# Scan of a spiral recurrence: neighbour terms split before the transposition, loaded tiles of one stage copied by ScalarE

## The edit

Before, each neighbour sum was formed in full on VectorE (a product over a window of seven, a reduction, and a product for the ring's own predecessor) and put three times into the columns that are turned; the rows for the rounded part and for what rounding lost were made after the turn, by ScalarE and VectorE. After, the terms of the sums stay apart, four for each group and kind: VectorE multiplies them with their coefficients, writes their rounded values twice and the lost part once into the columns, all ahead of the turn; each term has its own row after the turn, and the product with v_sel adds the terms. One copy by ScalarE then makes the rows ready. These sums now come ahead of the output update of the tile before in VectorE's order. In the stage of two groups, ScalarE copies the loaded tile to PSUM in place of TensorE's product by the identity, and TensorE adds two filler products per tile. In the stages of three and four groups TensorE's hand-over stays ahead of the add; in the others it goes behind it. The filler per tile in the stage of one group goes from eight products to seven.

```diff
-WIN = 7
+WIN = 4
...
+TERMS = (V_ROWS + 1) * WIN
+OWN_AT, IN_AT, BIAS_AT = 0, 64, 124
...
+def by_act(c):
+
+    return live(SEQ[c][0]) == 2
+
+
+def handed(c, who):
+
+    return sum(by_act(i) == who for i in range(c + 1))
...
+    j = part_i % IN_AT
+    term = (j < 3 * TERMS) & (part_i < BIAS_AT)
+    bias_hi, bias_lo = part_i == BIAS_AT, part_i == BIAS_AT + 1
     for i in range(V_ROWS):
-        sel[:, i] = ((part_i < 3 * B) & (part_i % B == i)) | (part_i == 3 * B) | (part_i == 3 * B + 1)
-    sel[:, V_ROWS] = part_i == 3 * B
-    sel[:, V_ROWS + 1] = part_i == 3 * B + 1
+        sel[:, i] = (term & (j % TERMS // WIN == i)) | bias_hi | bias_lo
+    sel[:, V_ROWS:] = np.stack([term & (j // TERMS != 1), term & (j // TERMS == 1), bias_hi, bias_lo,
+                                bias_hi | bias_lo], 1)
...
-                        sp.wait_ge(passed, c - PRE_SLOTS + 1)
+                        back = c - PRE_SLOTS
+                        sp.wait_ge(copied if by_act(back) else passed, handed(back, by_act(back)))
...
                 act.activation(psum[:, c % BANKS, :], psum[:, c % BANKS, :], ACT.Tanh).then_inc(th_ready, 1)
+                ahead = c + AHEAD
+                if ahead < TILES and by_act(ahead):
+                    act.wait_ge(pre_in[ahead % PRE_SLOTS], 16 * (ahead // PRE_SLOTS + 1))
+                    act.wait_ge(y_ready, ahead - BANKS + 1)
+                    act.activation(psum[:, ahead % BANKS, :], pre_t[:, ahead % PRE_SLOTS, :],
+                                   ACT.Copy).then_inc(copied, 1)
                 for part, level in HIGH_ROWS_AT.get(c, ()):
-
-                    n = S_COUNT[part, level]
-                    act.wait_ge(s_turned, n)
-                    act.activation(s_rows[0:96, part, :], psum[0:96, BANKS + part, 0:P], ACT.Copy).then_inc(hi_row, 1)
+                    act.wait_ge(s_turned, S_COUNT[part, level])
+                    act.activation(s_rows[0:BIAS_AT, part, :], psum[0:BIAS_AT, BANKS + part, 0:P],
+                                   ACT.Copy).then_inc(s_ready, 1)
...
-            own_ops, in_ops = 0, 0
-
-            def blocks(ap, i, n):
-                return ap[:, 0:3 * B].rearrange("p (k n) -> p k n", k=3)[:, :, i:i + n]
-
-            def thrice(ap, n):
-                return ap.rearrange("p (o n) -> p o n", o=1).broadcast_to([P, 3, n])
+            term_ops = 0
 
             def neighbours(part, level, c):
 
-                nonlocal own_ops, in_ops
+                nonlocal term_ops
                 g0, g1 = groups_of(part, level + 1)
-                n = g1 - g0
-                at_in, at_own = AT_IN[part, level], AT_OWN[part, level]
+                n = (g1 - g0 + 1) * WIN
+                at = COEF_AT[part, level]
+                by_kind = terms[part].rearrange("p (k n) -> p k n", k=2)
                 dve.wait_ge(y_ready, c + 1)
-                dve.tensor_tensor(win[part][:, 0:n + 1, :], hist[:, g0:g1 + 1, level + 1:level + 1 + WIN],
-                                  coef_in_sb[:, at_in:at_in + (n + 1) * WIN].rearrange("p (g w) -> p g w", w=WIN),
-                                  ALU.mult).then_inc(win_ready, 1)
-                dve.tensor_tensor(blocks(own[part], 0, n),
-                                  thrice(hist[:, g0:g1, PAD + level:PAD + level + 1].rearrange("p g o -> p (g o)"), n),
-                                  thrice(coef_own_sb[:, at_own:at_own + n], n), ALU.mult).then_inc(own_ready, 1)
-                own_ops += 1
-                dve.wait_ge(win_ready, S_COUNT[part, level])
-                dve.tensor_reduce(blocks(inner[part], 0, n + 1),
-                                  win[part][:, 0:n + 1, :].rearrange("p (o g) w -> p o g w", o=1).broadcast_to(
-                                      [P, 3, n + 1, WIN]), axis=AX.X, op=ALU.add).then_inc(in_ready, 1)
-                in_ops += 1
+
+                dve.tensor_tensor(by_kind[:, :, 0:n].rearrange("p k (g w) -> p k g w", w=WIN),
+                                  hist[:, g0:g1 + 1, level + 1:level + 8:2].rearrange(
+                                      "p (o g) w -> p o g w", o=1).broadcast_to([P, 2, g1 - g0 + 1, WIN]),
+                                  coef_sb[:, at:at + 2 * n].rearrange("p (k g w) -> p k g w", k=2, w=WIN),
+                                  ALU.mult).then_inc(terms_ready, 1)
+                term_ops += 1
                 if level % 8 == WRAP_LEVEL:
+
                     g, q = wrap_of(level)
                     if part_of(level + 1, g) == part:
                         body = level // 8
-                        dve.wait_ge(own_ready, own_ops)
-                        dve.scalar_tensor_tensor(out=blocks(own[part], g - g0, 1),
-                                                 in0=thrice(hist[:, g, PAD:PAD + 1], 1),
-                                                 scalar=wrap_sb[:, 0, body:body + 1],
-                                                 in1=blocks(own[part], g - g0, 1), op0=ALU.mult,
-                                                 op1=ALU.add).then_inc(own_ready, 1)
-                        own_ops += 1
-                        s = g if q else g + 1
-                        dve.wait_ge(in_ready, in_ops)
-                        dve.scalar_tensor_tensor(out=blocks(inner[part], s - g0, 1),
-                                                 in0=thrice(hist[:, s, PAD:PAD + 1], 1),
-                                                 scalar=wrap_sb[:, 1, body:body + 1],
-                                                 in1=blocks(inner[part], s - g0, 1), op0=ALU.mult,
-                                                 op1=ALU.add).then_inc(in_ready, 1)
-                        in_ops += 1
-                assert (own_ops, in_ops) == SUMS_DONE[part, level]
-
-            def sum_rows(part, level):
-                turned = psum[:, BANKS + part, 0:P]
-                n = S_COUNT[part, level]
-                dve.wait_ge(hi_row, n)
-                dve.tensor_tensor(s_rows[64:96, part, :], turned[64:96, :],
-                                  s_rows[64:96, part, :].bitcast(f32), ALU.subtract).then_inc(s_ready, 1)
+                        dve.wait_ge(terms_ready, term_ops)
+                        for kind, of in ((0, g), (1, g if q else g + 1)):
+                            to = by_kind[:, kind, (of - g0) * WIN:(of - g0) * WIN + 1]
+                            dve.scalar_tensor_tensor(out=to, in0=hist[:, of, PAD:PAD + 1],
+                                                     scalar=wrap_sb[:, kind, body:body + 1], in1=to, op0=ALU.mult,
+                                                     op1=ALU.add).then_inc(terms_ready, 1)
+                        term_ops += 2
+
+                dve.wait_ge(terms_ready, term_ops)
+                rows = columns[part].rearrange("p (k n) -> p k n", n=IN_AT)[:, 0:3:2, 0:3 * TERMS].rearrange(
+                    "p k (r n) -> p k r n", r=3)
+                dve.tensor_copy(rows[:, :, 0:2, 0:n].bitcast(f32r),
+                                by_kind[:, :, 0:n].rearrange("p k (o n) -> p k o n", o=1).broadcast_to(
+                                    [P, 2, 2, n])).then_inc(split_ready, 1)
+                done = 2 * S_COUNT[part, level]
+                dve.wait_ge(split_ready, done - 1)
+                dve.tensor_tensor(rows[:, :, 2, 0:n].bitcast(f32r), by_kind[:, :, 0:n], rows[:, :, 0, 0:n],
+                                  ALU.subtract).then_inc(split_ready, 1)
 
             for c in range(TILES):
                 dot(c)
+                for part, level in NEIGHBOURS_AT.get(c, ()):
+                    neighbours(part, level, c)
                 if c:
                     finish(c - 1)
-                for part, level in SUM_ROWS_AT.get(c, ()):
-                    sum_rows(part, level)
-                for part, level in NEIGHBOURS_AT.get(c, ()):
-                    neighbours(part, level, c)
-                for part, level in SUM_ROWS_NOW.get(c, ()):
-                    sum_rows(part, level)
             finish(TILES - 1)
...
+                if by_act(c):
+                    pe.wait_ge(copied, handed(c, True))
                 if level and c:
                     pe.wait_ge(s_ready, 1 + S_COUNT[part, level - 1])
                 pe.matmul(psum[:, c % BANKS, :], s_rows[:, part, :], v_sel[:, row, :], start=False,
-                          stop=True).then_inc(pre_ready, 1)
+                          stop=True, skip_group_check=by_act(c)).then_inc(pre_ready, 1)
 
             def turn(part, level):
-                a, b = own[part], inner[part]
-                t = psum[0:96, BANKS + part, 0:P]
-                own_n, in_n = SUMS_DONE[part, level]
-                pe.wait_ge(own_ready, own_n)
-                pe.wait_ge(in_ready, in_n)
-
-                pe.matmul(t, a, ident[:, :], start=True, stop=False)
-                pe.matmul(t, b[:, 0:3 * B], shift_sb[:, 0, :], start=False, stop=False)
-                pe.matmul(t, b[:, 1:3 * B + 1], shift_sb[:, 1, :], start=False, stop=True).then_inc(s_turned, 1)
-
```

(135 more changed lines are left out.)

## The computation

```python
h = relu(x)                                            # x: 32 x 56 x 56 x 256, f32
h = depthwise_3x3_dilated_2(h) + dw_bias
h = h @ pw_kernel + pw_bias                            # 256 -> 256
g = h * inv + (beta - moving_mean * inv)               # batch norm by stored moments
# then one scan over all 3136 points of the 56 x 56 grid, in a spiral from the centre:
def step(g, point):
    local = g[:, point, :]
    neigh = mean of g at the 2 to 4 grid neighbours (updated ones where the spiral has passed)
    u = concat(local, neigh)                           # 512
    y = tanh(u @ w1 + b1) @ w2 + b2                    # hidden 512, one number per image
    g[:, point, :] = local + y * w_y                   # rank one update
```

## Where the time went without the edit

| what | value |
|---|---|
| median of 3 runs | 4911.14 us (4906.23 to 4913.1) |
| profiled execution, its own time | 4917.09 us |
| its span in the profile | 4915.3 us |
| TensorE busy in the span | 4548.0 us (93%) |
| VectorE busy | 4007.8 us (82%) |
| ScalarE busy | 2524.1 us (51%) |
| chain that ended last | PE 69%, ACT 9%, DVE 9%, issue 8%, DMA 4% |
| DMA, mean over the span | 170 GB/s |

### Profiler output for the unedited kernel

How to read it: one execution, slowest core, us unless ns; L and a number is a source line. 1 busy time by engine, 2 the same in 40 slices (tenths; PEclk the granted TensorE clock), 3 DMA queues, 4 the chain that set the end, 5 groups by cost and what they waited for, 6 DMA issues and landing times.

```text
span 4915.3 us, 62803 instructions
## 1 busy us (share of the span) xinstructions
PE 4548.0 (93%) x19641; PEld 3325.6 (68%) x19641; DVE 4007.8 (82%) x6101; ACT 2524.1 (51%) x4459; POOL 3448.7 (70%) x2480
## 2 busy tenths in 40 slices
PE   4999999999999999999999999988888888887888
PEld 3788878888788887888888878744444444444445
DVE  7888888888886888888888888288888888877753
ACT  4566656666656565666666655433444444333321
POOL 2888888888887888888888888566666655554332
PEclk8999999999999999999999999999999999999999
DMA  4444444444444444444444442499999988876531
GB/s 100 128 137 133 136 131 139 131 136 130 141 130 138 129 136 133 133 138 133 138 131 136 132 138 106 174 310 297 291 314 294 287 272 259 248 228 194 174 126 36
DMA packets 395142, 835.36 MB, mean 170 GB/s; under 512 B 76864, under 2 KB 178496, under 8 KB 394688
## 3 DMA queue, kind: packets, MB, share of 16 engines
q1 hardware_dynamic: 249152, 417.31, 30.9%
q0 software_dynamic: 143408, 411.26, 22.4%
q10 hardware_dynamic: 2256, 2.77, 0.2%
HBM read 419.95 MB, written 425.85 MB: 172 GB/s over the span
## 4 chain that ended last, share of the span: by engine, by line
PE 69%; ACT 9%; DVE 9%; issue 8%; DMA 4%; POOL 1%; SPq 0%; DVEq 0%; POOLq 0%; ACTq 0%
PE psum L887 12%; PE psum L889 12%; PE psum L888 12%; PE psum L871 12%; PE psum L900 9%; DVE psum L733 4%; ACT relu_rows L548 4%; PE psum L860 3%; PE psum L909 3%; DMA out<-dw_rows 2%; PE psum L919 2%; ACT psum L566 1%; PE psum L921 1%; ACT u_hi L571 1%; PE psum L920 1%
## 5 line engine op out<-in xcount | busy, mean ns | idle before, releaser
L658 DVE SCALAR_TENSOR_TENSOR dw_rows<-relu_rows,taps,dw_rows 128x1792 f32<-128x1792 f32 x872 | 1804.2, 2080 | 6.2 <-ACT relu_rows L548 5.2
L448 POOL DMA_INDIRECT s_pre<-eo,wave_idx x784 | 1333.2, 1701 | 251.2 <-issue 220.0
L442 POOL DMA_INDIRECT s_x<-xo,wave_idx x784 | 1217.8, 1553 | 374.9 <-issue 227.2
L461 POOL DMA_INDIRECT out<-dw_rows x897 | 893.8, 996 | 836.6 <-DVE dw_rows L741 602.0
L887 PE MATMUL psum<-w_hi,u_hi 128*128 128x512 f32 x3136 | 1384.1, 441 | 0.0
L889 PE MATMUL psum<-w_hi,u_lo 128*128 128x512 f32 x3136 | 1232.2, 393 | 0.0
L888 PE MATMUL psum<-w_lo,u_hi 128*128 128x512 f32 x3136 | 1225.7, 391 | 0.0
L900 PE MATMUL psum<-dw_rows,ident 128*128 128x512 f32 x1794 | 958.9, 617 | 164.5 <-DVE near L733 158.2
L502 ACT ACTIVATE eo<-psum 128x512 f32<-128x512 f32 x784 | 468.3, 597 | 1226.5 <-PE psum L889 1156.8
L566 ACT ACTIVATE psum<-psum 128x512 f32<-128x512 f32 x897 | 522.1, 582 | 906.4 <-PE psum L909 906.4
L871 PE MATMUL psum<-pw,dw_rows 128*128 128x256 f32 x3136 | 818.8, 384 | 67.1 <-ACT psum L557 55.6
(11 more groups left out here) (92 smaller groups left out, 4011.2 us busy)
## 6 DMA issues: line engine op xcount, KB each, us to landing
dw_rows<-s_pre SPq DMA_DIRECT2D x615, 256.0 KB
x_tok<-x SPq DMA_DIRECT2D x112, 896.0 KB, 6.8
dw_rows<-s_x SPq DMA_DIRECT2D x615, 128.0 KB
dw_rows<-s_pre SPq DMA_DIRECT2D x169, 192.0 KB
dw_rows<-s_x SPq DMA_DIRECT2D x169, 96.0 KB
out<-dw_rows POOLq DMA_INDIRECT x897
s_x<-xo,wave_idx POOLq DMA_INDIRECT x784, 3.2
s_pre<-eo,wave_idx POOLq DMA_INDIRECT x784, 3.5
```

What stands on the lines that cost most here:

```text
L442: pool.indirect_dma_start(s_x, bass.IndirectOffsetOnAxis(wave_idx[:, n:n + 1], 0), xo[:, n % XO_SLOTS, :], None, bounds_check=TILES * P - ...
L448: pool.indirect_dma_start(s_pre, bass.IndirectOffsetOnAxis(wave_idx[:, n:n + 1], 0), eo[:, n % EO_SLOTS, :], None, bounds_check=TILES * P - 1,
L461: pool.indirect_dma_start(out_rows, bass.IndirectOffsetOnAxis(store_idx[:, c:c + 1], 0), o_t[:, c % OUT_SLOTS, :], None, bounds_check=OUT_ ...
L658: dve.scalar_tensor_tensor(out=dst, in0=pair_rows(relu_rows, k + ky - 1, c, 2 * kx * NB), scalar=taps[:, c, 3 * ky + kx:3 * ky + kx + 1], ...
```

## On the chip

The edit saved 3.1% of the run time.

The changed kernel takes 4758.73 us (median of 4 runs, 4755.92 to 4762.31) against 4908.68 us before in the same comparison: a ratio of 0.9694, 95% interval 0.9677 to 0.9711, or 150 us less. The profiled execution took 4755.92 us (span 4754.1 us) against 4917.09 us.

A forecast was written before the change was run, and what follows sets the result against it. The prediction took the loop through the engines to pace the stages with few groups and DMA those of six and seven; gains by stage summed to 125 us, 118 kept, giving 4793 us, range 4735 to 4845 us.

The forecast's parts named there:

- the split's term: Stage of two groups: 0.92 us leave the loop as ScalarE's copy goes straight to the add, plus the other part's 0.29 us.
- the update's: Stage of two groups: the loop loses the 0.48 us output update that stood ahead of the neighbour sums.
- a small cost inside the sum: Stage of two groups: 0.45 us put against the savings for the dependent copy and subtract and ScalarE's new 0.58 us hand-over.
- the term was 22: Stage of four groups: VectorE has 0.3 us less per level and part, estimated as 0.17 us times 128.
- the wait behind TensorE's hand-over: Stage of one group: 1.02 us of TensorE begun just before the split goes, about 0.4 us of it on the path.
- The 0.45 us deducted by estimate: Stage of one group: about 0.45 us comes back for the split ahead of the turn and filler pushed against the turn.
- The way to a slower kernel: Sums ahead of the update delay stores, stretching 576 DMA-paced tiles by 0.25 us each, 144 us: 4930 us; chance of slower 0.04.

## Afterwards

### Why the prediction was right, and which terms were mis-sized

The prediction was 4793 us, from 4735 to 4845 us, faster; the kernel took 4758.73 us against 4908.68 us. Direction and range held, but the gain is 150 us where 118 was forecast: the terms added up to 125, and 7 were held back without a stated reason. The scan works through stages of seven groups of rings down to one; by stage, in us:

| groups | forecast gain | measured gain (two profiles) |
|---|---|---|
| one | 22 | 23.4 |
| two | 38 | 34.6 |
| three | 29 | 25.9 |
| four | 22 | 33.0 |
| five | 10 | 18.5 |
| six and seven | 5 | 17.1 |

**The main cause.** It is the split of each term into its rounded and its lost part ahead of the turn (TensorE's transposition of the columns), which takes VectorE's old operation of 0.29 us, called the old split below, out from between ScalarE's copy of the turned rows and the add. With the new split and the new form of the sums alone, in the old order of work and with TensorE handing over everywhere, the kernel took 4788.23 us beside 4906.56 us before on the same chip: 118 of the 150 us. With two groups this shortens the loop; with three and four it frees VectorE's queue of a wait and of work. The new order, ScalarE's hand-over and the fillers bring the other 32.

**Two groups: the split's term was near, the update's was not.** The forecast took 5.3 us for the loop of two tiles and expected 4.05; one turn took 4.25 us in the trace of the changed kernel, and the stage's mean is 4.37. The 0.92 us between the end of ScalarE's copy and the end of VectorE's old split did leave the loop; the add now begins 0.15 us after the copy. With the new split alone, and nothing else of the change, the stage gained 30.9 of its 34.6 us, 0.97 us a loop, where the forecast had 0.92 and another 0.29 for the old split of the other part. The output update ahead of the sums was to be 0.48 us of the loop; put back there, it cost the stage 1.6 us, 0.05 us a loop. That the sum came so near is in part luck. The forecast took ScalarE's hand-over for a small cost inside the sum; with TensorE handing over ahead of the add, and the update back ahead of the sums, the stage took 143.6 us, and with everything 139.9, so the hand-over is a small part of that stage's gain too. With TensorE handing over behind the add it took 153.6 us.

**Three groups: near the right size by luck.** The forecast put its 29 us on 0.3 us less of VectorE's work for each level and part. There are 64 of these in the stage, which makes 19 us; it multiplied by the 96 tiles. The stage gained 25.9 us. With VectorE made to wait for the copy at the old place, without work, 9.9 us of it came back, and with a stand-in operation of 291 ns behind the wait 16.5: the work is worth about 7 us there, and the wait, which the forecast left out, 10. The other 9 were not measured alone.

**Four groups: the term was 22 and measured 33.** The forecast counted only VectorE's saved work. It missed that VectorE stood in line for ScalarE. The timeline of the kernel before, in that stage:

```profile
4202.58 0.48 DVE L741 SCALAR_TENSOR_TENSOR dw_rows<-dw_rows,near 128x256 f32<-128x256 f32 x1
...
4202.76 0.58 ACT L566 ACTIVATE psum<-psum 128x512 f32<-128x512 f32 x1 [1.23 <-PE psum L909]
...
4203.41 0.27 ACT L571 ACTIVATE u_hi<-psum 96x128 fp32r<-96x128 f32 x1
4203.72 0.29 DVE L797 TENSOR_TENSOR u_hi<-psum,u_hi 32x128 fp32r<-32x128 f32 x1 [0.66 <-ACT u_hi L571]
...
4204.04 0.76 DVE L733 CUSTOM_DVE_ANT_0 psum<-psum,dw_rows,b_col 128x512 f32<-128x512 f32 x1
...
4204.06 0.49 PE L909 MATMUL psum<-u_hi 128*128 128x512 f32 x1
```

The tanh (L566) was done at 4203.34, and VectorE was free from 4203.06, but the old split (L797) stood ahead of the dot product (L733) in its order and waited 0.66 us for the copy (L571), which ScalarE made after that tanh. The dot product began at 4204.04, 0.70 us after its input was there, and the add (L909) waited for the same operation. The list of waits of that stage (waiter, releaser, us in total, times, longest) says what this came to:

```profile
PEld psum L909 <- DVE u_hi L797: 41.9, 64, 0.8
DVE u_hi L797 <- ACT u_hi L571: 40.7, 63, 0.7
```

After the change, the add's wait for VectorE is gone from this list, and its wait for the copy is small:

```profile
PEld psum L912 <- ACT u_hi L590: 6.7, 27, 0.4
```

The Trainium skill, "PSUM — Partial Sum Buffer", section "Engine vs sequencer instructions", says that the queues of ScalarE, VectorE and GpSimd are strictly first in, first out; the trace agrees, with the 0.70 us that the dot product lost behind the old split. The wait was tested by itself: with VectorE made to wait for the copy at the old place, but with nothing to do there and nobody waiting for it, the stage of four rose by 13.1 us and that of three by 9.9. With a stand-in operation of 291 ns after the wait, they rose by 23.3 and 16.5 us. So about 13 of the 33 us with four groups are the wait, about 10 are the work, and the remaining 10 were not measured alone; the add, which no longer waits for VectorE, is the likely place, but that is argued from the list of waits.

**One group: the right sum from wrong terms.** The forecast took away the update (0.48 us), the old split (0.29) and the wait behind TensorE's hand-over (0.4) as if they followed one another. With the new split alone the stage took 157.0 us against 156.5 before: nothing, since TensorE's hand-over ran at the same time and the add came behind it anyway, 0.44 us after the end of ScalarE's copy before and 0.45 us after it with the new split alone. With the hand-over put back ahead of the add, everything else as changed, the stage took 150.3 us instead of 133.1: its place is worth 17.2 of 23.4 us. The update's place is worth 5.4 us, 0.17 us a tile and not 0.48. VectorE reads out the dot product's result in a row of 0.14 us. With the update behind them, the sums begin 0.17 us after the start of that row (4703.10 against 4702.93); with the update put back ahead of them they began 0.40 us after it (4700.48 against 4700.08 in that run's trace). So 0.23 us is saved there and not 0.48, and the turn now begins 0.20 us after the split, behind the filler. The 0.45 us deducted by estimate made the sum come out, which is luck.

**Five to seven groups: forecast 15, measured 36.** The forecast had DMA hold the stages of six and seven and put 10 us on that of five without a row. DMA was busy 0.88 to 0.93 of the time before and 0.90 to 0.94 after, and moved 299, 300 and 270 GB/s with seven, six and five groups before, 308, 305 and 290 after, so there was room. The new split alone brings the gain (354.4, 307.9 and 258.7 us with seven, six and five). VectorE's wait for the copy and the stand-in operation, put back beside the loop, do not take it away (348.4, 306.2 and 256.5 us), nor does the hand-over ahead of the add (356.1, 311.1 and 256.8). With five groups the add waited 16.6 us for the old split in 240 us before, which would explain that stage's 18.5 us; this is argued from the list of waits and was not tried. With six and seven it cannot be that: the trace of the kernel before has one wait of the add for the old split, of 0.7 us, in the stage of six and none in that of seven. Their 17.1 us stay open in cause, and the 13 us with seven in size too, as the changed versions spread there from 348.4 to 360.4 us in an order that no edit explains.

**The way to a slower kernel did not come about.** Sums ahead of the update were to delay the stores and stretch the 576 tiles of the fullest stages. Those stages became shorter. With the update put ahead of the sums again, the stages of five to seven took 920.0 us in sum against 922.8, and the whole kernel became about 12 us slower.

### What to carry to other kernels

When several engines pass one value around, look for an operation that waits for another engine in the middle of a queue: it delays what stands behind it, even where its own result is not late (here 13.1 us of a stage of 214.9 with a wait that nothing else needed); the row to look for is the wait of a small operation right before a large one whose input has long been there. Work that is done after a crossing of engines may have an earlier place: here the split moved ahead of the turn, onto the terms of the sums, and VectorE's busy time did not grow. Terms of a chain that overlap must not be added up: with one group the old split and the hand-over lay side by side, and taking the split away gave nothing while the hand-over stood there.

### What the runs showed of the hardware that was not expected

A VectorE copy of 128x32 numbers took 0.42 us in place of 0.18 us in some turns of the loop; in the stage of two, such a copy ended with GpSimd's scatter, as here in the trace of the changed kernel, where both end at 4555.11:

```profile
4554.14 0.97 POOL L476 DMA_INDIRECT out<-dw_rows  x1 [0.87 <-issue]
...
4554.69 0.42 DVE L797 CAST near<-near 128x32 fp32r<-128x32 f32 x1
```

Another copy of the same shape, at 4552.53, took 0.18 us within a scatter, so the cause is not settled; no run tested it.
